# Graph layer: the blocks of the node stage worked through inside the first region of the pair stage

## The edit

The node stage is taken out as a stage. Block 0 is worked through at the head of the pair stage; block c+1 is worked through beside the six groups of chunk c of the first region, its last product (v) beside the next chunk. It has one set of buffers and one bank of PSUM. The reciprocal root, before a power on GpSimd, becomes a logarithm, an exponential and one refining step on ScalarE and VectorE. The store of v is waited for before the window of the next chunk is loaded; a window's first row is limited so that it lies in blocks that are done, and the preparation tests that this holds. In the edge stage the low one-hots of a round are kept, one place for each of the 18 tiles, and used for both halves.

```diff
-            low_hot = sb("wlow_hot", [P, HOTS, 2, P], BF16)
+            low_hot = sb("wlow_hot", [P, DT, P], BF16)
...
-                                dve.tensor_scalar(low_hot[:, j % HOTS, t, :], iota_b[:, :], cols[:, par, 0, col:col + 1],
-                                                  None, ALU.is_equal)
+                                if half == 0:
+                                    dve.tensor_scalar(low_hot[:, col, :], iota_b[:, :], cols[:, par, 0, col:col + 1],
+                                                      None, ALU.is_equal)
...
                         dve.wait_ge(reached, 1)
+                        dve.scalar_tensor_tensor(out=ahead[:, :], in0=iota_w[:, 0:CH], scalar=-float(NB),
+                                                 in1=chunk_base[:, :], op0=ALU.mult, op1=ALU.add).then_inc(reached, 1)
+                        dve.wait_ge(reached, 2)
+                        dve.tensor_scalar(ahead[:, 0:1], ahead[:, 0:1], -float(NB), None, ALU.add).then_inc(reached, 1)
+                        dve.wait_ge(reached, 3)
+                        dve.tensor_reduce(reach[:, 7:8], ahead[:, :], mybir.AxisListType.X, ALU.max)
+                        dve.tensor_scalar(late[:, :], ahead[:, :], float(P), 0.0, ALU.add, ALU.max).then_inc(reached, 1)
+                        dve.wait_ge(reached, 4)
+                        dve.tensor_tensor(base_i[:, :], chunk_base[0:1, :], late[0:1, :], ALU.subtract)
...
-        with ExitStack() as s:
...
-            STEPS = [("scale", 0), ("join", 0), ("stats", 0), ("mean", 0), ("norm", 0), ("log", 0), ("X", 0), ("wait", 0),
-                     ("log", 1), ("u", 0), ("wait", 1), ("log", 2), ("V", 0)]
-            HALF = len(STEPS) // 2
...
+            xin, hid, x1, xT, low_n, v_sb = (sb(f"n1{name}", [P, NB]) for name in ("xin", "hid", "x1", "xT", "low", "v"))
...
+            mm_ps = back_ps[:, 1, :]
...
+                    if r == 0:
+                        chunk(0, r, None, CG, r, None, 1)
+                        with eng.Fori(1, BLOCKS - 1) as c:
+                            chunk(c, r, None, CG, r, c, c + 1)
+                        chunk(BLOCKS - 1, r, None, CG, r, BLOCKS - 1)
+                        for c in range(BLOCKS, hi):
+                            chunk(c, r, None, CG, r if c < hi - 1 else r + 1)
...
+                    def store_v(b):
+                        sp.wait_ge(nd["v"], nth_of(b))
+                        sp.sem_inc(sync_passed, 1)
+                        sp.dma_start(by_node(v_tab[node_rows(b), :]), split(v_sb[:, :])).then_inc(nd["v_out"], 16)
+                        sp.wait_ge(nd["v_out"], nth_of(b) * 16)
+                        sp.sem_inc(sync_passed, 1)
...
+                    def node_chunk(c, stored, node, following_node):
+                        for g in range(CG):
+                            load_group(c, g)
+                            if g == 2:
+                                if node is not None:
+                                    store_x1(node)
+                                if following_node is not None:
+                                    load_nodes(following_node)
+                            if g == 3:
+                                if stored is not None:
+                                    store_v(stored)
+                                load_window(c)
+                            if g == 4 and node is not None:
+                                store_xT(node)
+                            if g == 5 and node is not None:
+                                store_u(node)
...
+                    load_nodes(0)
...
+                    for g in range(CG):
+                        load_group(0, g)
+                    load_nodes(1)
+                    store_x1(0)
+                    store_xT(0)
+                    store_u(0)
+                    store_v(0)
+                    load_window(0)
...
+                    def turn_nodes(b):
+                        pe.wait_ge(nd["sp"], nth_of(b, 2, 0))
+                        if later(b):
+                            pe.wait_ge(nd["v"], nth_of(b) - 1)
+                        for j in range(4):
+                            col = slice(j * P, (j + 1) * P)
+                            m = pe.transpose(mm_ps[:, col], hid[:, col], ident[:, :])
+                        m.then_inc(nd["turned"], 1)
+                    def multiply_u(b):
+                        pe.wait_ge(nd["xT"], nth_of(b))
+                        pe.matmul(mm_ps, wts[:, WI, :], xT[:, :], start=True, stop=True).then_inc(nd["mm"], 1)
+                    def multiply_v(b):
+                        pe.wait_ge(nd["sp"], nth_of(b, 2, 1))
+                        for n in range(3):
+                            pe.matmul(split(mm_ps), ones_b[:, :], bj_parts[:, n, :].unsqueeze(1).to_broadcast([1, 4, P]),
+                                      start=n == 0, stop=False)
+                        for j in range(4):
+                            col = slice(j * P, (j + 1) * P)
+                            m = pe.matmul(mm_ps[:, col], xT[:, col], wts[:, WJ, :], start=False, stop=j == 3)
+                        m.then_inc(nd["mm"], 1)
...
+                                beside = (sum_back, first_back + k, k)
+                            if ending is not None and g == 0:
+                                beside = (multiply_v, ending)
+                            if node is not None and g == 3:
+                                beside = (turn_nodes, node)
+                            if node is not None and g == 4:
+                                beside = (multiply_u, node)
...
+                    def normalise(b):
+                        dve.wait_ge(nd["x_in"], nth_of(b) * 16)
+                        if later(b):
+                            dve.wait_ge(nd["turned"], nth_of(b) - 1)
+                        tiles = bass.ds(b * 4, 4)
+                        dve.tensor_tensor(split(hid[:, :]), conv_sums[:, tiles, :],
+                                          dis[:, tiles].unsqueeze(2).to_broadcast([P, 4, P]), ALU.mult
+                                          ).then_inc(nd["scaled"], 1)
+                        dve.wait_ge(nd["scaled"], nth_of(b))
+                        dve.scalar_tensor_tensor(out=hid[:, :], in0=hid[:, :], scalar=0.0, in1=xin[:, :], op0=ALU.max,
+                                                 op1=ALU.add).then_inc(nd["joined"], 1)
+                        dve.wait_ge(nd["joined"], nth_of(b))
+                        for j in range(4):
+                            m = dve.bn_stats(stats[:, j, :], hid[:, j * P:(j + 1) * P])
+                        m.then_inc(nd["stats"], 1)
+                        dve.wait_ge(nd["stats"], 1)
+                        dve.wait_ge(nd["stats"], nth_of(b))
+                        for j in range(4):
+                            m = dve.bn_aggr(mv[:, j, :], stats[:, j, :])
+                        m.then_inc(nd["mv"], 1)
+                        dve.wait_ge(nd["mv"], nth_of(b))
+                        if later(b):
+                            dve.wait_ge(nd["lnvar"], nth_of(b) - 1)
+                        dve.tensor_scalar(var[:, :], mv[:, :, 1], EPS, None, ALU.add).then_inc(nd["var"], 1)
+                    def x1_of(b):
+                        dve.wait_ge(nd["root"], nth_of(b))
+                        dve.tensor_tensor(step[:, 0, :], var[:, :], root[:, :], ALU.mult).then_inc(nd["rstd"], 1)
+                        dve.wait_ge(nd["rstd"], nth_of(b, 3, 0))
+                        dve.scalar_tensor_tensor(out=step[:, 1, :], in0=step[:, 0, :], scalar=-0.5, in1=root[:, :],
+                                                 op0=ALU.mult, op1=ALU.mult).then_inc(nd["rstd"], 1)
+                        dve.wait_ge(nd["rstd"], nth_of(b, 3, 1))
+                        dve.scalar_tensor_tensor(out=rstd[:, :], in0=step[:, 1, :], scalar=1.5, in1=root[:, :],
+                                                 op0=ALU.add, op1=ALU.mult).then_inc(nd["rstd"], 1)
+                        dve.wait_ge(nd["rstd"], nth_of(b, 3, 2))
+                        if later(b):
+                            dve.wait_ge(nd["x1_out"], nth_of(b) * 16 - 16)
+                        for j in range(4):
+                            col = slice(j * P, (j + 1) * P)
+                            m = dve.tensor_scalar(x1[:, col], hid[:, col], mv[:, j, 0:1], rstd[:, j:j + 1],
+                                                  ALU.subtract, ALU.mult)
+                        m.then_inc(nd["x1"], 1)
+                        dve.wait_ge(nd["x1"], nth_of(b))
+                        dve.tensor_scalar(low_n[:, :], x1[:, :], CAP, None, ALU.min).then_inc(nd["low"], 1)
+                    def soft_x(b):
+                        dve.wait_ge(nd["ln"], nth_of(b, 3, 0))
+                        dve.tensor_tensor(hid[:, :], x1[:, :], low_n[:, :], ALU.max).then_inc(nd["sp"], 1)
+                    def cap_u(b):
+                        dve.wait_ge(nd["mm"], nth_of(b, 2, 0))
```

(149 more changed lines are left out.)

265 lines of the change are left out of this document (38 added, 227 removed).

## The computation

```python
x1 = layernorm(x + relu(segment_sum(norm[:, None] * x[src], dst)))      # edge stage, then node stage
xs = softplus(x1)
u  = softplus(xs @ Wi.T + bi)                                           # node stage
v  = softplus(xs @ Wj.T + bj)                                           # node stage: v is taken per edge
u  = u + segment_sum(v[dst] * (edge_attr_64 @ Wg.T), src)               # pair stage
for k in range(3):                                                      # last stage
    u = u + softplus(softplus(u) @ W1[k].T + b1[k]) @ W2[k].T + b2[k]
out = layernorm(x1 + gate * xs + softplus(u) @ Wv.T + bv)
```

## Baseline

| engine | busy us | share of the span |
|---|---|---|
| TensorE (PE) | 6492.1 | 89% |
| VectorE (DVE) | 5236.8 | 72% |
| GpSimd (POOL) | 4811.4 | 66% |
| ScalarE (ACT) | 2410.3 | 33% |

### Profiler output for the unedited kernel

How to read it: one execution, slowest core, us unless ns; L and a number is a source line. 1 busy time by engine, 2 the same in 40 slices (tenths; PEclk the granted TensorE clock), 3 DMA queues, 4 the chain that set the end, 5 groups by cost and what they waited for, 6 DMA issues and landing times. The chain is left out here.

```text
span 7282.9 us, 154636 instructions
## 1 busy us (share of the span) xinstructions
PE 6492.1 (89%) x40083; PEld 4710.3 (65%) x40083; DVE 5236.8 (72%) x20997; ACT 2410.3 (33%) x4537; POOL 4811.4 (66%) x4878
## 2 busy tenths in 40 slices
PE   3999999999997598999999999999999999998765
PEld 2666666666664366667777777777777777777533
DVE  8888888888887755555676766766776666766687
ACT  3555555555554422221111211112111111110154
POOL 3777777777774067777777777777777777773000
PEclk5999999999998676667998988988999989999877
DMA  5444444444444422223455454554554455546511
GB/s 176 138 130 128 133 125 136 121 135 121 135 121 127 145 85 80 81 81 114 142 147 142 136 151 143 145 142 137 148 147 142 128 151 148 149 140 189 162 56 38
DMA packets 557740, 946.02 MB, mean 130 GB/s; under 512 B 152813, under 2 KB 351722, under 8 KB 556938
## 3 DMA queue, kind: packets, MB, share of 16 engines
q1 hardware_dynamic: 378154, 574.21, 28.8%
q0 software_dynamic: 179296, 369.11, 16.3%
HBM read 576.33 MB, written 359.99 MB: 129 GB/s over the span
## 5 line engine op out<-in xcount | busy, mean ns | idle before, releaser
L1945 POOL DMA_INDIRECT sorted_rows<-p_out,p_sidx x3128 | 3106.0, 993 | 977.3 <-issue 934.2
L1200 POOL DMA_INDIRECT wgot<-y_parts,widx x1650 | 1599.8, 970 | 575.8 <-issue 501.1
L1282 PE MATMUL wdense_ps<-yb,wcounts 128*128 128x384 bf16 x8036 | 1651.6, 326 | 0.9 <-issue 0.9
L1428 ACT CAST wcounts<-wcounts_ps 128x686 bf16<-128x686 f32 x1476 | 1245.5, 844 | 901.0 <-PE wcounts_ps L1236 876.6
L1997 PE MATMUL p_back_ps<-p_back_hot,p_back 128*128 128x128 f32 x8000 | 1086.2, 294 | 38.9 <-DVE p_back_hot L2107 38.1
L2072 DVE TENSOR_SCALAR p_hot<-p_ends_ps,p_wbase 128x512 f32<-128x512 f32 x782 | 585.1, 748 | 703.9 <-PE p_ends_ps L1973 676.2
L1282 PEld LDWEIGHTS wdense_ps<-yb,wcounts 128*128 128x128 bf16 x8036 | 786.2, 98 | 458.0 <-issue 2.0
L1997 PEld LDWEIGHTS p_back_ps<-p_back_hot,p_back 128*128 128x128 f32 x8000 | 997.6, 203 | 100.8 <-DVE p_back_hot L2107 46.8
L1981 PE MATMUL p_filt_ps<-p_wg,p_attr 64*128 64x128 f32 x6256 | 1055.6, 317 | 0.3 <-DMA p_attr<-in_attr_t 0.2
L1981 PEld LDWEIGHTS p_filt_ps<-p_wg,p_attr 64*128 64x128 f32 x6256 | 888.1, 216 | 200.8 <-issue 199.1
L1990 PE MATMUL p_values_ps<-p_window,p_hot 128*128 128x128 f32 x6256 | 1016.7, 314 | 0.0
(11 more groups left out here) (241 smaller groups left out, 5972.5 us busy)
## 6 DMA issues: line engine op xcount, KB each, us to landing
p_back<-sorted_rows SPq DMA_DIRECT2D x500, 516.0 KB
p_attr<-in_attr_t SPq DMA_DIRECT2D x782, 128.0 KB
sorted_rows<-zeros SPq DMA_DIRECT2D x39, 2515.5 KB
sorted_rows<-p_out,p_sidx POOLq DMA_INDIRECT x3128
wgot<-y_parts,widx POOLq DMA_INDIRECT x1650
p_rows<-rows_tab SPq DMA_DIRECT2D x782, 2.0 KB
y_parts<-yb SPq DMA_DIRECT2D x7, 1344.0 KB, 5.7
p_window_in<-v_tab SPq DMA_DIRECT2D x131, 64.0 KB
```

The costliest lines, as they stand in the source:

```text
L1200: pool.indirect_dma_start(out=got[:, par, t, :], out_offset=None, in_=y_parts, in_offset=bass.IndirectOffsetOnAxis(ap=idx[:, par, t:t + 1] ...
L1282: m = pe.matmul(sums_ps[:, par, 0:3 * P], counts[:, at, :], yb[:, at, :, :].rearrange("p n f -> p (n f)"), start=at == 0, stop=at == 2 * Y ...
L1428: act.copy(counts[:, half * YH:(half + 1) * YH, 2 * j * SPAN:(2 * j + 2) * SPAN].rearrange("p b (t d) -> p t b d", d=SPAN), counts_ps[:, b ...
L1945: pool.indirect_dma_start(out=sorted_rows, out_offset=bass.IndirectOffsetOnAxis(ap=sidx[:, g, k:k + 1], axis=0), in_=rows[:, g, k, :], in_ ...
```

## Measured

Change in run time: -0.59%.

The changed kernel took 7,259.29 us, the median of five runs (7,254.81 to 7,263.98), against 7,301.23 us of five runs of the kernel before (7,296.95 to 7,311.92): a ratio of 0.9941, 95% interval 0.9930 to 0.9952. It is faster by 42 us, where 121 us were forecast (the forecast was 7,185 us; the terms of its sum give 7,195). The profiled execution took 7,259.29 us with a span of 7,257.2 us; the profiled one before was quicker than its median, so the two spans differ by 25.7 us only.

What follows compares the result with a forecast made beforehand. TensorE was taken to pace the edge stage, and GpSimd's scatters the first pair region before, with VectorE's work and waits lengthening its chunks afterwards. 7,306 - 215 + 107 - 3 gave about 7,195 us; predicted 7,185, range 7,105 to 7,270.

Steps and rivals of the forecast that it cites:

- the terms of its sum: Whole kernel: 7,306 less 215 at the head, plus 107 in the first region, less 3, about 7,195 us.
- Taking the node stage out: Between edge stage and first scatter: block 0 alone replaces the node stage, scatters starting about 215 us sooner.
- 10 us of node work: Pair stage's first region: VectorE's added work per block, about 8 us, 9 to 10 with the longer root.
- 7 us of waiting for TensorE: Pair stage's first region: VectorE's waits per chunk, 165.5 us over 23 chunks before the change, kept in the sum.
- stalls at the two products: Pair stage's first region: VectorE's new waits for products bring a chunk to 34 to 36 us from 30.3, 107 us lost.
- later regions don't change: Pair stage after its first region: claimed to take the same time as before, no term in the sum.
- Keeping the low one-hots: Edge stage: about 390 us off VectorE, not the limit there as TensorE is busy 793 of 800 us; given 5 us.
- The head: Start of the pair stage: block 0 alone as a serial chain, about 45 us to the first scatter.

## Review

### Why the forecast had the direction right and three times the size

**The main cause.** Taking the node stage out won 227 us, 12 more than forecast, but the work moved into the pair stage's first region is not hidden there: that region took 987.1 us instead of 821.5. Groups go round a ring: TensorE needs VectorE's one-hots for the next ranks, VectorE needs TensorE's ends, ranks and products, ScalarE copies values between them, each engine in its own order, and GpSimd scatters what VectorE has multiplied. Before, that ring was in the mean faster than GpSimd, which issued without pause at 1.26 us a scatter. Each inserted piece of node work takes its time in the ring, and the other engine stands meanwhile: VectorE 3.3 us a chunk before the product v, then TensorE 1.8 us for one-hots that come behind VectorE's next piece. The chunk went from 30.4 to 37.2 us, with VectorE busy 24.4 us of it and GpSimd waiting 7.1 us for VectorE's products. That the work itself brings the loss was shown from both sides, beside about 7,252 us at full width on the same chip: with VectorE's node work a quarter as wide the kernel took 7,125.75 us and the region 849.2 us; with TensorE's node products a quarter as wide, 7,182.89 us and, in the quickest execution, 898.5 us. One wait of 3.3 us a chunk on VectorE, taken away by normalising the next block first, gave 1.2 us a chunk, and the kernel took 7,224.28 us: the waits are part of it, and most of what one wait gives comes back as another. How much of the loss goes through TensorE's clock is open (below).

**The step that failed.** The forecast added up a chunk of the first region from VectorE's side: 16.6 us of its own work, 10 us of node work and 7 us of waiting for TensorE, 33.6 in all, and with stalls at the two products that VectorE now waits for 34 to 36 us, 107 us for the region. The mechanism was right and the size was off: 6.8 us a chunk were lost, not 4.3, 166 us in all. The 10 us of node work were too many (VectorE is busy 24.4 us a chunk, 8 more than before). The waits were too few: 12.8 us a chunk (37.2 less 24.4), where the sum has 7 and a little. Between 2,450 and 3,050 us, 5.4 of them are for TensorE's ends, 4.0 for the two products, and 2.1 for ScalarE's copy of the values, a wait that the sum did not have; no run shortened ScalarE's node work. The 7 us had been read from a stretch (165.5 us of waits between 2,600 and 3,300 us) in which GpSimd set the pace, so that TensorE's changes between its clock levels cost nothing.

**The clock.** In the changed region TensorE's granted clock is 0.50 or 1.00, 0.66 in the mean. From 2,450 to 3,050 us it falls 23 times, once in each chunk at first and twice from 2,790 us on, each time 1.3 to 1.8 us after TensorE took up work again when it had stood 1.5 or 1.8 us for VectorE's one-hots. At half clock TensorE's own group takes about 5.8 us without a break, and VectorE waits up to 3.8 us for its ends. The Trainium skill, "TensorE: Matmul & The Clock Gate", Part 1, tells of two states, 1.2 and 2.4 GHz, for a core's own activity; the records here hold 0.50 and 1.00 alone, and agree. With the same work, the length of a chunk goes with its time at half clock. In the changed kernel a chunk with 16.0 us at half clock took 33.0 us and one with 20.5 took 34.5, no more than forecast; of the other chunks with a block beside them, all but the first had 23.9 to 27.5 and took 37.4 to 37.8. With VectorE's node work a quarter as wide, chunks with 6.8 us took 28.6 to 30.0 us and those with 27.3 took 36.1; the mean time at half clock was 14.6 us a chunk there, against 24.7 in the changed kernel, so part of what that run won came with the clock. VectorE, busy 24.5 us in either, stood 8.5 us in the changed kernel's chunk of 33.0 us and 13.1 us in one of 37.5. No run changed the clock by itself: the waits are longer at half clock, and the falls come behind waits, so the two are not separated.

**The step that was missing.** The forecast said that later regions don't change. They took 63 us more in the two profiled executions; the mean over four traces with the pair stage as before is 3,250 us, over four with the changed one at full width 3,297 us, so about 47 us. With 47 in place of 63 the stretches add up to the 42 us between the medians. Every scatter is dearer by 11 to 14 ns at the median, 958 against 969 to 972, from the first ones of the stage on: over some 2,480 scatters that is 27 to 35 us. Scatters of more than 1,100 ns are also more frequent, 58 to 82 a region against 49 to 74 in regions two to five of the same eight traces. In the mean a scatter of these regions takes 1,025 ns instead of 1,006 in these traces, and 19 ns times 2,480 are the 47 us. What makes them dearer stays open. It isn't the number of the semaphore (958 ns with 24 unused semaphores more in the kernel before, 969 ns with the old numbers in the changed one), nor the want of a power on GpSimd ahead of them (971 ns with one), nor the split loop with the tiles taken (958 ns). Nor is GpSimd slower as a whole: the gather of the edge stage, another indirect transfer, has a median of 949 ns in both profiled executions.

**What was underrated.** Keeping the low one-hots was given 5 us, as TensorE was busy 99.2% of the edge stage. It brought 24 us at the end of that stage, 20 us on the kernel by itself (7,275.33 us). A busy share of 99% hid it: in 800 us TensorE did 5,100 matmuls instead of 5,014, 1.7% more, though it had stood idle only 0.8% of that time. That the ends of matmuls are modelled in the records may be why; it was not tested. With the same edit the loads of code in each pass of the loop stopped. The Trainium skill, "Runtime: NRT & Kernel Launch", section "Instruction fetch mechanics", says that a taken branch whose target lies outside the blocks at hand forces a fetch; the trace agrees as far as it goes, with five loads of 8,192 bytes a pass before and none after, but it shows no branch and no wait for a load. Whether the fewer operations or the missing loads gave the 24 us was not separated.

**What was right.** The head: block 0 alone and the first group took 37 us from the end of the edge stage to the first scatter, where 45 were expected, so the scatters began 253 us sooner, 25 of them from the edge stage, where 215 were forecast.

### What to carry to other kernels

When work is moved beside a loop that another engine paces, do not add it to busy times: walk once round the ring of waits, and add each insertion to the ring together with the stop that it makes on the other side. An engine at 55% busy may have no room if its idle time is waiting in order. Give the sum once for each clock level of TensorE, since a wait that was free while another engine set the pace is not free afterwards; here a chunk of the same work took 33 us or 37.5. Where a product is waited for, put independent work between its issue and its use, but expect only a part of the wait back.

### What the runs showed that was not expected

- A loop that loads code in every pass shows in the DMA queues as instruction packets: 184 of 8,192 bytes in 1,900 us of the edge stage, and none once VectorE's loop was shorter. The 24 us that the stage gained may be theirs or the missing operations'.
- The same scatter instruction, with the same tiles, has a shortest time of 954 ns in one program and 965 to 968 ns in another, in regions two to five. Over the 2,480 scatters of these regions 11 to 14 ns are some 27 to 35 us; the rest of the 47 us lies in more frequent scatters of over 1,100 ns.
